# Cross-attention and feed-forward: four row tiles of the output projection moved into the last two attention batches

## The chip, the cores and the metric

The kernel runs on one core of one Trainium2 chip, in a single launch. The metric is the device time of that launch in microseconds (us). Matrix products run on TensorE (PE; its weight loads are listed as PEld), elementwise work on VectorE (DVE) and ScalarE (ACT), a few long sums on GpSimd (POOL), and SyncE (SP) issues all DMAs from one queue, in program order. Each engine runs its own instructions in order and waits on semaphores for the others.

## What is computed

```python
# x [16, 112, 1024], ctx [16, 375, 1024]; 32 query heads of 32, 8 key/value heads
q = (layernorm(x) @ Wq) per head;  k, v = (ctx @ Wk), (ctx @ Wv), each shared by 4 query heads
probs = softmax(q k^T / sqrt(32));  out = probs v, heads side by side   # [16, 112, 1024]
x = x + out @ Wo                                                      # output projection
g = layernorm(x) @ w1.T;  u = layernorm(x) @ w3.T                      # w1, w3 [3584, 1024], scaled per 128 x 128 block
x = x + (silu(g) * u) @ w2.T                                          # w2 [1024, 3584]
```

All products are made in split form: each operand is cut into a high and a low part, and three products (high x high, low x high or high x low, and the third of these) are added in PSUM (`split_product`, lines 84 to 86).

## The kernel before, in words

The program has four stages, each a block of its own, with a barrier of all engines between them: `queries()`, `attention()`, `mixing()` and the feed-forward `ffn()`.

`attention()` walks over 16 batches as a software pipeline. Body b does, at once: the transposes of the context of batch b+3 (`trans`), its key and value projections for batch b+2 (`proj`), the scores' maxima for batch b+1 (`score`: PE line 831 makes a 112 x 375 score block per head, DVE line 696 takes the maximum), and the attention proper of batch b (`attn`: PE line 907 makes transposed scores, ACT line 800 the exponentials, PE line 924 the products with v, POOL lines 645 and 649 the sums of the exponentials, PE line 816 their column sums, DVE line 678 the reciprocals, POOL line 656 the scaling). A body has 32 steps. Each engine goes through the steps in order; the tables `HEADS`, `KV_AT`, `T_STEP`, `PV`, `SUMS` and `INV` say what stands in which step. Transposed scores stand in steps 6 to 29, the products with v in 19 and 31, sums in 2 (of the batch before) and 22. The first four stages run out at different bodies: body 13 (B - 3) is the last that projects, body 14 (B - 2) has scores and attention only, body 15 (B - 1) attention only.

The negated maxima of a batch reach the transposed scores as two more rows of the operand `qst`: PE line 842 transposes them, DVE splits them, and SP stores the two rows with line 575. PE waits for them (`nm_loaded`) ahead of the first transposed scores, in step 6. SP's queue in body b holds, in this order: those two rows, the store of the attention result of batch b-1, context loads, K stores and the loads of the operands of batch b+2 (`load_stacks`, lines 613 and 616). In body 14 `load_wo` adds 32 DMAs of 128 KB, the projection's weights Wo.

`mixing()` works on 14 row tiles of 128 tokens. At its start ACT (line 1019) and DVE (line 90) split Wo into `m_w_h` and `m_w_l`, eight pieces each. Then for tile t: the tile's attention rows are loaded and split (ACT line 1002, DVE line 90), PE makes 2 x 8 split products of 512 columns (48 matmuls) into one pair of banks, DVE's `residual_norm` adds x, stores the sum and normalizes it (lines 1045 to 1061), and PE transposes the result (line 1103, eight transposes), one tile behind the products. ACT copies the transposed tiles out (line 1014), for tiles 7 to 13 into one of two buffers `xs` that SP stores (line 970). Beside them `Ahead` prepares the first weights of the feed-forward.

## Time and profile before

| | us |
|---|---|
| median of 3 runs | 2506.35 |
| lowest and highest of them | 2501.25, 2508.3 |
| span of the profiled execution | 2511.5 |
| PE busy in the span | 2424.5 (97%) |
| DVE busy | 1727.6 (69%) |
| ACT busy | 979.1 (39%) |
| POOL busy | 576.1 (23%) |

The profiled execution has no time of its own beside its span; the span is 5.2 us (0.2%) above the median of the runs. Times of instructions below are microseconds from the start of the span. A matmul's start and the next one's start are the measure of what it costs in a dense stretch, since they overlap. "PEclk" in a row of stretches is the granted clock as a share of 2.4 GHz: 1.00 is 2.4 GHz and 0.50 is 1.2 GHz. In the trace a product of plain fp32 operands (lines 816, 924) shows as two records each, so its counts are twice those of the program.

### The profile page before, as it was taken

What the parts mean: (1) busy time and instruction counts of PE and PEld (TensorE: products, weight loads), DVE (VectorE), ACT (ScalarE), POOL (GpSimd) and SP (SyncE); (2) the same over time, 40 slices, a digit from 0 to 9 for tenths busy, and PEclk for the clock granted to TensorE, in tenths of its full rate; (3) what the DMA queues carried; (4) which work ended last, traced back from release to release, by engine and by line L of the source; (5) the groups of instructions that cost most, each with busy time, mean ns of one, the idle gap of its engine ahead of it and who ended that gap; (6) DMA issues with size and microseconds to landing.
All of it is one profiled execution on the core that took longest, in us unless ns stands there. A gap on an engine that the chain in (4) does not pass through costs nothing.

```text
span 2511.5 us, 35414 instructions
## 1 busy us (share of the span) xinstructions
PE 2424.5 (97%) x12682; PEld 2069.3 (82%) x12682; DVE 1727.6 (69%) x2639; ACT 979.1 (39%) x1673; POOL 576.1 (23%) x305
## 2 busy tenths in 40 slices
PE   7998999999999699799999999999999989999999
PEld 7997878878876388699999988998899978888887
DVE  6425777777776446788888889898889874445442
ACT  3212445444454422444444445344443342323221
POOL 1000354454454400011111111332333320000000
PEclk9998999999998799899999999999999999999999
DMA  7534555455545345465655554666676687565652
GB/s 225 174 96 135 146 135 146 131 142 143 133 113 130 86 155 168 126 203 168 186 170 168 165 151 148 181 180 183 194 211 182 172 284 228 170 186 151 186 163 84
DMA packets 369146, 408.04 MB, mean 162 GB/s; under 512 B 125824, under 2 KB 324096, under 8 KB 359152
## 3 DMA queue, kind: packets, MB, share of 16 engines
q1 hardware_dynamic: 369008, 406.22, 56.7%
q8 instruction: 85, 1.39, 0.2%
q14 instruction: 53, 0.43, 0.1%
HBM read 252.99 MB, written 152.70 MB: 162 GB/s over the span
## 4 chain that ended last, share of the span: by engine, by line
PE 44%; DVE 9%; issue 3%; DMA 2%; ACT 0%; DVEq 0%; ACTq 0%
PE bank L84 15%; PE bank L85 15%; PE bank L86 15%; DVE g_WL L90 2%; DMA stash<-weight_scratch 2%; DVE g_su L1731 1%; DVE stash L1736 1%; DVE g_XL L90 1%; DVE stash L1228 1%; DVE stash L1226 1%; DVE xT L1723 1%; DVE stash L1225 1%; DVE stash L1249 0%; ACT g_XH L1659 0%; ACT g_WH L1198 0%
## 5 line engine op out<-in xcount | busy, mean ns | idle before, releaser
L84 PE MATMUL bank<-g_XH,g_WH 128*128 128x448 f32 (+1 forms) x2254 | 847.1, 376 | 30.2 <-DVE g_XL L90 15.9
L86 PE MATMUL bank<-g_XH,g_WL 128*128 128x448 f32 (+1 forms) x2254 | 845.0, 375 | 0.0
L85 PE MATMUL bank<-g_XL,g_WH 128*128 128x448 f32 (+1 forms) x2254 | 844.9, 375 | 0.0
L84 PEld LDWEIGHTS bank<-g_XH,g_WH 128*128 128x128 f32 x2254 | 424.5, 188 | 93.7 <-DVE g_WL L90 18.1
L86 PEld LDWEIGHTS bank<-g_XH,g_WL 128*128 128x128 f32 x2254 | 424.6, 188 | 55.3
L85 PEld LDWEIGHTS bank<-g_XL,g_WH 128*128 128x128 f32 x2254 | 424.7, 188 | 54.3
L90 DVE TENSOR_TENSOR g_WL<-stash,g_WH 128x512 fp32r<-128x512 f32 (+1 forms) x417 | 349.3, 841 | 75.8 <-ACT g_WH L1198 47.1
L1198 ACT ACTIVATE g_WH<-stash 128x512 fp32r<-128x512 f32 x392 | 241.7, 628 | 398.9 <-PE bank L86 245.1
L696 DVE TENSOR_REDUCE a_nm<-bank 112x1 f32<-112x375 f32 x512 | 264.9, 531 | 117.1 <-PE bank L831 113.8
L800 ACT ACTIVATE a_pr<-bank 125x448 f32<-125x448 f32 x384 | 204.0, 545 | 204.4 <-PE bank L907 150.8
L649 POOL TENSOR_TENSOR a_prsum<-a_pr 125x1792 f32<-125x1792 f32 x32 | 129.3, 4042 | 363.0 <-ACT a_pr L800 363.0
L1731 DVE TENSOR_TENSOR g_su<-bank,g_su 128x448 f32<-128x448 f32 x280 | 170.5, 609 | 37.2 <-PE bank L86 37.0
L831 PE MATMUL bank<-a_kst,a_qst 96*112 96x376 f32 x512 | 183.5, 368 | 5.4 <-DVE a_nm L696 2.5
L831 PEld LDWEIGHTS bank<-a_kst,a_qst 96*112 96x112 f32 x512 | 91.8, 180 | 71.3 <-DVE a_nm L696 34.2
L1609 POOL TENSOR_TENSOR g_Sh<-stash 128x448 f32<-128x448 f32 x28 | 39.1, 1398 | 474.1 <-DVE stash L1736 474.1
L907 PE MATMUL bank<-a_qst,a_kst 98*125 98x448 f32 x384 | 145.9, 390 | 0.0
L645 POOL TENSOR_TENSOR a_prsum<-a_prsum,a_pr 125x1792 f32<-125x1792 f32 x32 | 128.6, 4018 | 1.8
L678 DVE RECIPROCAL a_l<-a_l 128x112 f32<-128x112 f32 x128 | 106.7, 839 | 25.5 <-ACT a_l L754 25.5
L84 PE MATMUL bank<-a_w_h,a_cT_h 128*125 128x256 f32 x384 | 111.9, 291 | 0.0
L86 PE MATMUL bank<-a_w_h,a_cT_l 128*125 128x256 f32 x384 | 107.8, 281 | 0.0
L85 PE MATMUL bank<-a_w_l,a_cT_h 128*125 128x256 f32 x384 | 107.7, 281 | 0.0
L1398 ACT ACTIVATE g_WH<-stash 128x1792 fp32r<-128x1792 f32 x25 | 42.6, 1703 | 157.4 <-PE bank L86 146.3
(132 smaller groups left out, 3617.8 us busy)
## 6 DMA issues: line engine op xcount, KB each, us to landing
stash<-in_L_ffn_w SPq DMA_DIRECT2D x168, 256.0 KB, 5.2
weight_scratch<-stash SPq DMA_DIRECT2D x28, 1024.0 KB, 7.6
stash<-weight_scratch SPq DMA_DIRECT2D x28, 1024.0 KB, 5.4
h_scratch<-g_Sh SPq DMA_DIRECT2D x112, 224.0 KB, 2.8
down_scratch<-xT SPq DMA_DIRECT2D x98, 256.0 KB, 3.0
stash<-in_ctx SPq DMA_DIRECT2D x48, 500.0 KB
stash<-h_scratch SPq DMA_DIRECT2D x25, 896.0 KB, 6.4
a_qst<-q_scratch SPq DMA_DIRECT2D x96, 224.0 KB, 4.7
```

Of the source, the lines that this page charges most:

```text
L84: pe.matmul(acc, lh, rh, start=first, stop=False, skip_group_check=onto)
L85: pe.matmul(acc, lh, rl, start=False, stop=False, skip_group_check=onto)
L86: return pe.matmul(acc, ll, rh, start=False, stop=last, skip_group_check=onto)
L90: return nc.vector.tensor_tensor(dst, src, hi.bitcast(f32), ALU.subtract)
L645: pool.tensor_tensor(prsum[:], prsum[:], pr[0:CK, :, 2, :], ALU.add).then_inc(all_added, 1)
L649: pool.tensor_tensor(prsum[:], pr[0:CK, :, 0, :], pr[0:CK, :, 1, :], ALU.add).then_inc(two_added, 1)
L696: nc.vector.tensor_reduce(nm[:, 1 - par, h:h + 1], s_bank[h % 2][0:SQ, 0:SK], AX.X, ALU.max, negate=True).then_inc(max_done, 1)
L800: nc.scalar.activation(pr[0:CK, r, c, :], st_bank[u % 3][0:CK, 0:J * SQ], ACT.Exp, scale=SCALE).then_inc(exp_done, 1)
L831: pe.matmul(s_bank[h % 2][0:SQ, 0:SKP], qst[0:96, 1 - par, g, j * SQ:(j + 1) * SQ], kst[0:96, 1 - par, g, :], start=True, stop=True).then_ ...
L907: pe.matmul(st_bank[u % 3][0:CK, 0:J * SQ], kst[0:98, par, g * R + r, c * CK:(c + 1) * CK], qst[0:98, par, g * R + r, :], start=True, stop ...
L1198: nc.scalar.activation(WH[:, i, :, :], w_source(mi, i), ACT.Copy).then_inc(w_hi, 1)
L1731: nc.vector.tensor_tensor(su[:, slot, :], acc[mi % 2][:, 0:TB], su[:, other, :], ALU.add).then_inc(summed, 1)
```

## The change

The projection of tiles 0 to 3 is made inside bodies 14 and 15. Wo is loaded in two halves in body 13, one ahead of the K store and one after the last operand loads of that body; it is split piece by piece in steps 0 to 17 of body 14. A unit is the split product of one tile, one piece c of Wo and one half n of the columns: three matmuls of 512 columns. Tile 0's 16 units stand in eight steps of body 14, and the other 48 units are laid over steps 23 to 30 of body 14 (one each), all 32 steps of body 15 (one each), and behind body 15, four ahead of the last column sums and four after them. Results of tiles 0 to 3 are copied by ACT from PSUM into SBUF and wait there. In `mixing()` DVE begins with the residual and norm of these four tiles, PE with the products of tile 4. Accumulators rotate over three bank pairs there instead of one, and the transposes stand two tiles behind the products: tiles 0 and 1 after the products of tile 4, 2 and 3 after those of tile 5, then t - 2 after t, and the last three together at the end. Attention's and mixing's buffers are placed by hand at fixed addresses so that the Wo parts have room in both stages. In the last stage the residual loads of the second half share one semaphore, on which DVE waits in product i == 3.

```diff
+        def act_split_wo(c):
+            nc.scalar.wait_ge(wo_loaded[c // (KT // 2)], 16 * R * (KT // 2))
+            nc.scalar.activation(wo_h[:, c, :], stash[:, WO_ROWS[c], :], ACT.Copy
+                                 ).then_inc(wo_hi, 1)
+        def dve_split_wo(c):
+            nc.vector.wait_ge(wo_hi, c + 1)
+            to_lo(wo_l[:, c, :], stash[:, WO_ROWS[c], :], wo_h[:, c, :]).then_inc(wo_lo, 1)
+        def y_product(pe, acc, t, n, c):
+            cols = slice(n * FB, (n + 1) * FB)
+            last = split_product(pe, acc, (at_h[:, t % 2, c, :], at_l[:, t % 2, c, :]),
+                                 (wo_h[:, c, cols], wo_l[:, c, cols]), c == 0, c == KT - 1)
+            if c == KT - 1:
+                last.then_inc(y_made, 1)
...
+                WO_AT = dict(zip((0, 2, 4, 7, 9, 12, 15, 17), range(KT)))
+                EARLY_SPLIT = {(B - 2, 0): 0, (B - 2, 19): 1, (B - 1, 1): 2, (B - 1, 12): 3}
+                EARLY_COPY = {(B - 2, 22): 0, (B - 1, 9): 1, (B - 1, 25): 2}
+                EARLY_AT = {(B - 2, s + 3): [(0, c, n) for n in range(2)]
+                            for s, c in WO_AT.items()}
+                units = [(t, c, n) for t in range(1, EARLY) for c in range(KT) for n in range(2)]
...
+                def early_product(pe, t, c, n):
+                    if c == 0:
+                        pe.wait_ge(nm_lo, B - (t < 2))
+                        if t == 3:
+                            pe.wait_ge(early_copied, 2 * (t - 2) + n + 1)
+                        elif t == 1:
+                            pe.wait_ge(early_copied, n + 1)
+                        pe.wait_ge(at_lo, t + 1)
+                    if t == 0 and n == 0:
+                        pe.wait_ge(wo_lo, c + 1)
+                    y_product(pe, early_bank(t, n)[:, :], t, n, c)
...
-                            if isinstance(b, int) and b == B - 2:
+                            if isinstance(b, int) and b == B - 3:
                                 sp.wait_ge(t_done, NT * B)
-                                sp.wait_ge(v_moved, B)
-                                load_wo(sp)
+                                load_wo(sp, range(KT // 2))
+                                load_early(sp, 0)
...
                             if proj:
                                 load_stacks(i, par, b, 1)
+                            if isinstance(b, int) and b == B - 3:
+                                load_wo(sp, range(KT // 2, KT))
+                            if isinstance(b, int) and b == B - 2:
+                                for t in range(1, EARLY):
+                                    sp.wait_ge(wo_lo, t)
+                                    load_early(sp, t)
...
+            sets = bank[0:2], bank[4:6], bank[6:8]
+            TURN = {EARLY: (0, 1), EARLY + 1: (2, 3), NT_TOK - 1: (NT_TOK - 3, NT_TOK - 2)}
+            for t in range(EARLY + 2, NT_TOK - 1):
+                TURN[t] = (t - 2,)
...
+                    for t in range(EARLY, NT_TOK):
+                        products(t)
+                        for n in TURN[t]:
+                            transposes(n)
+                    transposes(NT_TOK - 1)
...
-                            nc.vector.wait_ge(d_y_loaded[1][t], 32 * len(rows(1, t)))
+                            nc.vector.wait_ge(d_y_loaded[1][t], 32 * sum(len(rows(1, k)) for k in range(MT)))
```

SP's queue from the last operand loads of body 13 to the first DMAs of body 14, before (613 and 616 are the operand loads, 575 the rows of maxima, 564 the store of the attention result, 151 Wo):

```order
L613 DMA a_kst<-k_scratch 32x4x376
L616 DMA a_qst<-q_scratch 32x4x448
L575 DMA a_qst<-a_nm_h 1x32x112
L575 DMA a_qst<-a_nm_l 1x32x112
L564 DMA attn_scratch<-a_o 128x4x112
L151 DMA stash<-in_L_xattn_Wo 32x1024 x32
L564 DMA attn_scratch<-a_o 128x4x112
```

The same place after the change (732 and 735 are the operand loads, 688 the rows of maxima, 677 the store, 182 Wo, 191 the attention rows of tiles 1 to 3):

```order
L732 DMA a_kst<-k_scratch 32x4x376
L735 DMA a_qst<-q_scratch 32x4x448
L182 DMA stash<-in_L_xattn_Wo 32x1024 x16
L688 DMA a_qst<-a_nm_h 1x32x112
L688 DMA a_qst<-a_nm_l 1x32x112
L677 DMA attn_scratch<-a_o 128x4x112 x2
L191 DMA stash<-attn_scratch 128x8x128 x3
```

Sixteen Wo loads now stand ahead of the two rows of maxima of batch 14; the other sixteen are in body 13, ahead of the K store, and not in this piece.

PE at the start of body 14, before (842 transposes the maxima, 831 makes a score block, 816 the column sums of batch 13, 907 is the first of the transposed scores):

```order
L842 MATMUL bank<-ident,a_nm 32x112
L831 MATMUL bank<-a_kst,a_qst 112x376 x2
L816 MATMUL bank<-a_prsum,a_ones 32x448 x4
L831 MATMUL bank<-a_kst,a_qst 112x376 x4
L907 MATMUL bank<-a_qst,a_kst 125x448
L831 MATMUL bank<-a_kst,a_qst 112x376
```

The same place after (978, 967 and 952 are those operations; 85 to 87 are one unit of tile 0, whose operands all lie in the buffer called arena):

```order
L978 MATMUL bank<-ident,stash 32x112
L967 MATMUL bank<-a_kst,a_qst 112x376 x2
L952 MATMUL bank<-a_prsum,a_ones 32x448 x4
L967 MATMUL bank<-a_kst,a_qst 112x376
L85 MATMUL bank<-arena 128x512
L86 MATMUL bank<-arena 128x512
L87 MATMUL bank<-arena 128x512
```

After the fourth score block of the batch two units follow, of which the first is shown; two more stand two steps later, still ahead of the first transposed scores.

## Rows read from the trace of the kernel before

**Rows 1.** The page's first line.
```profile
span 2511.5 us, 35414 instructions
```

**Rows 2.** Stretches of the span: length, busy time of each engine, granted clock, DMA share, GB/s.
```profile
790.00:794.00 4.00, 2.39 (x10) 0.69 (x11) 0.98 (x2) 0.18 (x1) 3.06 (x2) 0.62 0.81 157
794.00:808.00 14.00, 13.29 (x36) 7.99 (x39) 12.10 (x23) 6.88 (x13) 5.05 (x3) 0.50 0.44 113
854.00:863.00 9.00, 0.20 (x1) 0.23 (x2) 5.70 (x7) 3.88 (x5) 1.13 (x1) 0.50 0.25 71
867.00:1028.00 161.00, 160.70 (x757) 133.69 (x756) 88.31 (x175) 38.30 (x65) 7.12 (x13) 1.00 0.51 153
```

**Rows 3.** Who waited for whom, 780 to 862: total us, times, longest.
```profile
PEld bank L816 <- POOL a_prsum L645: 12.9, 4, 3.8
```

**Rows 4.** PE in order of time: start, us, what, count, idle time before.
```profile
788.67 0.26 PE L842 MATMUL bank<-ident,a_nm 112*32 112x112 f32 x1
...
795.88 0.57 PE L907 MATMUL bank<-a_qst,a_kst 98*125 98x448 f32 x1
...
821.82 0.27 PE L842 MATMUL bank<-ident,a_nm 112*32 112x112 f32 x1
...
852.07 1.43 PE L816 MATMUL bank<-a_prsum,a_ones 125*32 125x448 f32 x8 [2.62 <-POOL a_prsum L645]
862.80 0.76 PE L84 MATMUL bank<-m_w_h,m_a_h 128*128 128x512 f32 x1 [9.30 <-DVE m_w_l L90]
```

**Rows 5.** PE in order of time: what its instructions cost in dense stretches.
```profile
760.04 0.37 PE L907 MATMUL bank<-a_qst,a_kst 98*125 98x448 f32 x1
760.25 0.33 PE L831 MATMUL bank<-a_kst,a_qst 96*112 96x376 f32 x1
...
819.43 2.46 PE L924 MATMUL bank<-a_pr,stash 125*32 125x448 f32 x24
...
863.36 0.63 PE L85 MATMUL bank<-m_w_l,m_a_h 128*128 128x512 f32 x1
863.79 0.63 PE L86 MATMUL bank<-m_w_h,m_a_l 128*128 128x512 f32 x1
...
886.52 0.39 PE L86 MATMUL bank<-m_w_h,m_a_l 128*128 128x512 f32 x1
886.75 1.03 PE L1103 MATMUL bank<-ident,m_xn 128*128 128x128 f32 x8
887.74 0.47 PE L84 MATMUL bank<-m_w_h,m_a_h 128*128 128x512 f32 x1
```

**Rows 6.** Groups of DVE instructions, 788 to 862: busy us, mean ns of one, idle before.
```profile
L678 DVE RECIPROCAL a_l<-a_l 128x112 f32<-128x112 f32 x21 | 16.5, 823 | 25.5 <-ACT a_l L754 25.5
L696 DVE TENSOR_REDUCE a_nm<-bank 112x1 f32<-112x375 f32 x32 | 16.1, 529 | 10.5 <-PE bank L831 9.9
...
L90 DVE TENSOR_TENSOR m_w_l<-stash,m_w_h 128x1024 fp32r<-128x1024 f32 x1 | 1.2, 1218 | 0.0
```

**Rows 7.** SP's DMA issues in order of time: start, us of issuing, what, count.
```profile
790.11 1.58 SPq L575 DMA_DIRECT2D a_qst<-a_nm_l  x1
...
800.84 15.06 SPq L151 DMA_DIRECT2D stash<-in_L_xattn_Wo  x32
```

**Rows 8.** Two stretches in which DMAs run without a break (columns as in Rows 2).
```profile
787.00:793.00 6.00, 3.49 (x28) 1.02 (x20) 3.39 (x8) 0.54 (x1) 5.86 (x3) 0.83 1.01 214
802.00:821.00 19.00, 17.86 (x87) 8.11 (x90) 12.52 (x24) 9.80 (x20) 12.56 (x4) 0.75 0.99 228
```

**Rows 9.** PE at the end of mixing, in order of time.
```profile
1028.33 1.04 PE L1103 MATMUL bank<-ident,m_xn 128*128 128x128 f32 x8
```

**Rows 10.** SP at the end of mixing, in order of time.
```profile
1030.13 4.17 SPq L970 DMA_DIRECT2D x_scratch<-m_xs  x2
```

**Rows 11.** ACT at the start of the feed-forward, in order of time.
```profile
1037.77 1.70 ACT L1659 ACTIVATE g_XH<-xT 128x1792 fp32r<-128x1792 f32 x1 [4.01 <-PEq L956]
```

**Rows 12.** DMA issues by line, 858 to 1040: count, KB each, median us to landing.
```profile
x_scratch<-m_xs SPq DMA_DIRECT2D x7, 512.0 KB, 4.2
```

More of the change, by code:

```diff
@@ L928, in body @@
                                         last.then_inc(pv_done, 1)
+                                for unit in EARLY_AT.get((b, s), ()) if isinstance(b, int) else ():
+                                    early_product(pe, *unit)
                         each(pe, body)
+                        for unit in EARLY_END[:len(EARLY_END) // 2]:
+                            early_product(pe, *unit)
                         sums(B - 1, 1)
+                        for unit in EARLY_END[len(EARLY_END) // 2:]:
+                            early_product(pe, *unit)
@@ new lines, in mixing, with o_bank @@
+            t_done, t_out = s_("t_done"), s_("t_out")
+            t_bank = bank[2:4]
+            sets = bank[0:2], bank[4:6], bank[6:8]
+            TURN = {EARLY: (0, 1), EARLY + 1: (2, 3), NT_TOK - 1: (NT_TOK - 3, NT_TOK - 2)}
+            for t in range(EARLY + 2, NT_TOK - 1):
+                TURN[t] = (t - 2,)
+            assert sum(TURN.values(), ()) != () and sorted(sum(TURN.values(), ())) == list(
+                range(NT_TOK - 1))
+            def o_bank(t, n):
+                return sets[(t - EARLY) % 3][n]
@@ L1308, in ffn @@
                            + [su[:, :, :].rearrange("p k n -> p (k n)")[:, k * FB:(k + 1) * FB] for k in range(2)])
-                d_y_loaded = [[sem(f"d_y_loaded{r}{t}") for t in range(MT)] for r in range(2)]
+                d_y_loaded = [[sem(f"d_y_loaded{t}") for t in range(MT)], MT * [sem("d_y_rest_loaded")]]
                 d_a_loaded = [sem("d_a_loaded0"), sem("d_a_loaded1")]
```

421 lines of the change are left out of this document (233 added, 188 removed).

## The prediction, as put on record before the changed kernel ran

> **What bounds the kernel now.** I first read the page, whose span is the sum's own frame [rows 1]: PE is busy for 97% of it, so time can only come from stretches where PE waits or runs at the lower clock, or from PE work taken away. The change takes none away: it moves 4 x 48 matmuls. The stretches [rows 2] then show where PE is loose: bodies 14 and 15, from the transposed maxima of batch 14 at 788.67 to the last column sums, which end at 853.5, and the gap up to the first product of mixing at 862.80 [rows 4]. From 790 to 808 the granted clock is 0.62 and then 0.50, though PE counts as busy; in 854 to 863 PE does nothing. The waits say who holds PE in these bodies: POOL's sums of exponentials, 12.9 us in four waits [rows 3], and DVE's maxima. Mixing itself, 867 to 1028, is dense at the full clock, with DVE busy for 88 of 161 us [rows 2]: there PE is the bound. So products that move out of mixing save their full price there and fill looser time in bodies 14 and 15. The question is how much longer those get.
>
> **What PE's work costs.** In mixing a matmul of 512 columns starts 0.23 us after the one before it, at the half clock 0.43 [rows 5]. From the first product at 862.80 to the last transposes at 1028.33 [rows 4, 9] it is 165.5 us. A group of eight transposes takes 0.99 [rows 5]. With 12 such groups (about 10.8, as the next product begins under the end of one) and some 2 us for the start at the half clock, 14 x 48 matmuls come to 0.227 each, 10.9 a tile. A unit of three is 0.68. In attention a transposed score costs 0.21 [rows 5]; a score block has fewer columns and I take 0.17. The products with v of half a batch take 2.46 [rows 5], a round of column sums about 1 (it shows 1.43 at a lower clock [rows 4]).
>
> **Step A, the start of body 14.** Before, the first transposed scores begin at 795.88, 7.2 us behind the transposed maxima [rows 4]; they waited for the rows of maxima, whose second DMA had been issued at 790.11 and took 1.58 to issue [rows 7]. Now sixteen Wo loads stand between. SP issued 32 in 15.06 us [rows 7], so sixteen take 7.5, and SP comes to the rows at 796.5 rather than 789.6. The data queue behind them too: the operand loads keep the DMA engines busy from 787 to 793, and sixteen Wo loads, 2.1 MB, at 228 GB/s [rows 8] take 9.2 more, to about 802. Before, the first transposed scores began 2.9 us after the engines had been through what lay ahead at 793, so the rows' own flight is at most that; I take 2.0, and the wait ends at about 804.2. Queued behind them is all of PE from step 6 on, thus ACT's exponentials, POOL's sums, and DVE's maxima after the second next head. Bounds: if only the issue counts and the rows pass the Wo data, the wait ends at 796.5 + 1.1 + 2.0, say 800; if they wait for all of it and the flight is 2.9, at 805. I stay near the late end, since 790.11 to 795.88 shows rows that waited while other loads ran. PE is not idle all this time: the first four units at the half clock (12 x 0.43, 5.2 us) stand ahead of the wait, and by itself PE would come to step 6 at about 800.
> The Trainium skill (DMA: Bandwidth & Descriptors, section Queues, rings and completion order) says that each DMA engine takes the descriptors of a ring in order and that a completion count lands only after that engine's earlier writes. By that rule the rows do wait for their engine's part of the Wo data, and the sum stays at the late end; a queue without that order would give 4 us less. The trace agrees as far as it goes (the rows before landed after the operand loads), but no row shows small rows behind Wo loads.
>
> **Step B, the rest of body 14.** From step 6 on PE has 26 score blocks (4.4), 24 transposed scores (5.0), two products with v (4.9), a round of sums (1.0) and 20 units (13.6): 28.9 at the full clock. DVE has 26 maxima at 0.47 to 0.53, seven reciprocals at 0.8, and six splits of 1.2 [rows 6], some 26. Neither fits beside the other without loss, as a score block waits for the maximum two heads before it, and tile 0's units wait for the split of their piece of Wo: laid out step by step they hold each other up for about 4 us. PE starts at the half clock and regains the full one after a dense run, as at 862.80, where the half clock lasted about 3.5 us; that costs 2. So 35 us, and the maxima of batch 15 are transposed at 839.5 instead of 821.8: +17.7. Bounds: 29 if DVE hides, 41 if the clock stays low for half of it.
>
> **Step C, body 15 to the last column sums.** PE has 24 transposed scores (5.0), 32 units (21.8), the products with v (4.9), two rounds of sums (1.9), then four units (2.7) and the last sums (1.0): 37.3. POOL's four sums of 4 us now have a body of that length to hide in (before it was 31.7 long, 821.8 to 853.5), so I give 1.2 for waits left: 38.5. The last sums end at 878.0, +24.5.
>
> **Step D, into mixing.** Before, the first product came 9.3 after the last sums and waited for the first piece of Wo's low part [rows 4]. That split of 1.2 [rows 6] is gone from the path, the rest (copy, four reciprocals, scaling, barrier, the split of tile 4) is not: 8.1. The last four units and the copy of tile 3 lie under it. First product of tile 4 at 886.1, +23.3.
>
> **Step E, ten tiles instead of fourteen.** 10 x 10.9 for products, 11 groups of transposes up to the last product at 0.9 (9.9), 1.8 for the lower clock after the gap, as PE again has stood still, and 1.8 for what the new order adds: two pairs of transposes in a row that wait for ACT to empty a bank, and DVE, which has five norms to do before it can split tile 6. The last product ends at 886.1 + 122.5 = 1008.6, before at 1028.3: -19.7. So the eight splits of Wo (DVE 9 us) and 43.6 us of products leave mixing, and 24 come back in attention. DVE's four added norms there are covered by the products of tiles 4 and 5; without that cover they would cost at most 25 (88 us of DVE over 14 tiles, 6.3 each, splits and all [rows 2]).
>
> **Step F, the end of mixing.** Transposes of tiles 11 to 13 and two of their copies now come after the last product, and the copy of tile 12 needs the store of tile 10, which SP issues only behind the residual of tile 13. Before, SP issued the store of tile 12 at 1030.13, 1.8 after the last product, and that of 13 at the end of 4.17 [rows 10], 5.5 after it; the next block began 9.4 after it, at 1037.77 [rows 11]. Now: store of 10 at +1.8, landed at +6.0 by the median of 4.2 [rows 12], copy of 12, store of 11 landed at about +7.6, copy of 13 done at +8.8, its store, and the block 4.0 later at +12.9: +3.5. Bounds 0 and 6.
>
> The other edits (placement, results of tiles 0 to 3 kept in SBUF, one semaphore in the last stage, whose loads are issued many products before the wait) I take at nothing: 0 to 1.
>
> **Sum.** -19.7 + 3.5 = -16.2 against the span of 2511.5, which gives 2495.3. The median of the runs is 5.2 below that span; 2506.35 - 16.2 is about **2490**.
>
> **Rivals.**
> (1) *The rows of maxima are not late and DVE hides* (chance 0.25). For it: PE has 5 us of units to do ahead of the wait. Then A gives back 4 and B 4 to 6: gain 25, 2481. Against it: the issue alone is 7 us later.
> (2) *The gain is eaten, no change* (0.09). B at its upper bound (+6), C +4 as ACT and PE wait on each other around the products with v, F +2: gain about 4, 2502.
> (3) *The other side, slower: the clock stays at 1.2 GHz through body 14* (0.07). Rows 2 show 14 us at 0.50 with a PE that counts as busy for 13.3 of them: many small waits kept it low. If that held on with the units between, step B's 28.9 would be 58 dense at the half clock, 23 more than the 35 I took: 7 slower than before, 2513. It decides from about 32 of the 58 us at the low clock. Against it: a dense run at 863 ended the low clock within 4 us, and units of tile 0 come six matmuls at a time. The Trainium skill (TensorE: Matmul & The Clock Gate, section HAM oscillation) has it that waits between short bursts keep throwing the array back to the lower clock; by that rule this rival is what a chopped body 14 would do. The trace agrees in 794 to 808.
> (4) *The moved products fit entirely* (0.05): bodies 14 and 15 grow by 12 only, gain 29, 2477.
> The forecast itself has 0.54; its own range is 2483 to 2498.
>
> **How the numbers follow.** About 0.3% (7.5 us) is what a measurement of this kernel can tell from no change. Faster by more than that, below 2498.8: forecast, (1) and (4), less the forecast's upper edge, 0.83. Within it: 0.10. Slower: 0.07. The range leaves out the far ends of (2), (3) and (4): 2474 to 2504.
>
> **What would show it.** Right: in body 14 PE waits for the DMA of the second row of maxima and resumes 14 to 16 us after its transpose; bodies 14 and 15 take 51 and 38 us; the first product of mixing comes 8 us after the last sums; no PE wait over 1 us between the products of tiles 4 and 13; ACT waits for the x_scratch store of tile 10 at the end. Wrong: a granted clock of 0.5 beyond ten us of body 14; a PE wait on DVE's splits of Wo in each step; or transposes in mixing that wait for norms.

## The result, and the profile after

| | before | after |
|---|---|---|
| median of 20 runs each, us | 2504.08 | 2499.78 |
| lowest and highest, us | 2500.86, 2512.86 | 2493.15, 2510.62 |
| span of the profiled execution, us | 2511.5 | 2501.0 |

The ratio is 0.998, 95% interval 0.997 to 0.9989. The change gains about 4 us, a quarter of the 16 forecast. It is inside the full range of 2474 to 2504, which counted an eaten gain in at a chance of 0.09, but outside the forecast's own range of 2483 to 2498, and inside the bound of 0.3% that was to count as no change (the interval, from 20 runs each, still leaves out 1).

The stretches of the changed kernel, cut at the milestones that the steps of the prediction speak of (transposed maxima of batch 14, first transposed scores, transposed maxima of batch 15, last sums, first product of tile 4, last product, feed-forward; columns as in [rows 2]):

```profile
788.28:803.37 15.09, 7.95 (x29) 5.10 (x27) 11.50 (x14) 2.85 (x4) 5.41 (x2) 0.77 0.99 214
803.37:847.36 43.99, 37.15 (x165) 24.59 (x165) 29.50 (x39) 19.93 (x34) 17.88 (x5) 0.85 0.16 41
847.36:886.18 38.82, 38.58 (x210) 26.37 (x206) 9.28 (x12) 18.72 (x35) 21.07 (x8) 1.00 0.20 60
886.18:894.35 8.17, 2.95 (x12) 2.10 (x12) 4.26 (x6) 2.80 (x4) 1.13 (x1) 0.85 0.10 28
894.35:1018.70 124.35, 121.29 (x568) 100.83 (x569) 79.45 (x167) 31.59 (x58) 7.15 (x13) 0.98 0.60 176
1018.70:1035.33 16.63, 3.96 (x25) 3.15 (x24) 4.72 (x9) 5.06 (x7) 0.55 (x1) 0.69 0.70 219
```

The first two rows are body 14, the third is body 15 with what hangs on it. Together 247.05 us; before, from the same first milestone to the feed-forward's first product, 253.0. So the stretch that the change touches gained 6.0 us, where the sum had said 16.2. The feed-forward took 1469.8 us in the trace before and 1465.7 in this one. In traces of experiments that leave it untouched it took 1457.9 to 1468.5, so its difference is no effect that a single profile can show. I therefore judge steps by these milestones and kernels by their runs.

One row carries the miss. From 803.37 to 847.36 PE takes 43.99 us and is busy for 37.15 of them, at a mean granted clock of 0.85. Step B had 35 us. All else is within 2 us of its step. The clock was at 1.2 GHz in four pieces of that row, each of which begins behind a wait of PE and in all of which PE is busy throughout:

```profile
803.37:806.60 3.23, 3.23 (x8) 2.75 (x9) 0.55 (x1) 2.04 (x3) 0.00 (x0) 0.50 0.00 0
810.00:813.40 3.40, 3.40 (x10) 2.80 (x10) 2.83 (x6) 0.27 (x1) 0.00 (x0) 0.51 0.00 0
823.70:827.10 3.40, 3.40 (x14) 1.53 (x16) 3.40 (x1) 0.00 (x0) 3.19 (x1) 0.50 0.79 209
833.94:837.30 3.36, 3.36 (x13) 1.68 (x14) 1.71 (x4) 2.79 (x6) 0.00 (x0) 0.50 0.02 5
```

What PE waited for in body 14, in order of time (records of PE, idle time before in brackets; 967 score block, 1043 transposed scores, 952 column sums):

```profile
794.92 0.76 PE L85 MATMUL bank<-arena 128*128 128x512 f32 x1 [1.94 <-DVE arena L91]
...
803.37 0.74 PE L1043 MATMUL bank<-a_qst,a_kst 98*125 98x448 f32 x1 [2.67 <-DMA a_qst<-a_nm_l]
...
809.73 0.54 PE L85 MATMUL bank<-arena 128*128 128x512 f32 x1 [1.20 <-DVE arena L91]
...
817.01 0.51 PE L85 MATMUL bank<-arena 128*128 128x512 f32 x1 [0.49 <-DVE arena L91]
...
822.44 0.43 PE L967 MATMUL bank<-a_kst,a_qst 96*112 96x376 f32 x1 [2.53 <-DVE stash L818]
...
833.94 1.72 PE L952 MATMUL bank<-a_prsum,a_ones 125*32 125x448 f32 x8 [2.44 <-ACT a_o L874]
```

The second is the wait of step A. The others name DVE and ACT. What DVE did, splits of Wo and of attention rows (line 91; the last one shown is tile 1's) among its other work:

```profile
789.98 4.79 DVE L91 TENSOR_TENSOR arena<-stash,arena 128x1024 fp32r<-128x1024 f32 x2
795.61 1.21 DVE L91 TENSOR_TENSOR arena<-stash,arena 128x1024 fp32r<-128x1024 f32 x1
...
815.74 1.21 DVE L91 TENSOR_TENSOR arena<-stash,arena 128x1024 fp32r<-128x1024 f32 x1
...
819.35 2.58 DVE L91 TENSOR_TENSOR arena<-stash,arena 128x1024 fp32r<-128x1024 f32 x1
823.37 4.60 DVE L91 TENSOR_TENSOR arena<-stash,arena 128x1024 fp32r<-128x1024 f32 x1
...
832.97 1.23 DVE L91 TENSOR_TENSOR arena<-stash,arena 128x1024 fp32r<-128x1024 f32 x1 [3.22 <-ACT arena L218]
```

and POOL in the same time:

```profile
787.63 3.98 POOL L767 TENSOR_TENSOR a_prsum<-a_prsum,a_pr 125x1792 f32<-125x1792 f32 x1
791.57 2.12 POOL L778 TENSOR_TENSOR a_o<-a_o,a_l 128x448 f32<-128x448 f32 x1
816.10 4.74 POOL L771 TENSOR_TENSOR a_prsum<-a_pr 125x1792 f32<-125x1792 f32 x1 [22.41 <-ACT a_pr L926]
820.80 2.12 POOL L778 TENSOR_TENSOR a_o<-a_o,a_l 128x448 f32<-128x448 f32 x1
822.88 4.00 POOL L767 TENSOR_TENSOR a_prsum<-a_prsum,a_pr 125x1792 f32<-125x1792 f32 x1
```

A split is 1.2 us [rows 6]. The one begun at 823.37 stands beside a POOL sum that runs from 822.88 to 826.88, and it ends at 827.97, 1.09 after it: nearly all of it was done after POOL had finished. The one of 819.35 met the sum of 816.10, which ended at 820.84, and ended at 821.93, again 1.09 later. The pair begun at 789.98 ends at 794.77, and POOL's scaling takes 2.12 between them. The scaling took 1.13 in e6 below, where no split was near. And the POOL sum of 816.10, which began inside the split of 815.74, took 4.74 where the next body's took 4.06. The two engines take turns, whole instructions at a time. The Trainium skill (SBUF — State Buffer, section "SBUF: two separate sides") says so: a DVE operation with two SBUF inputs and a GpSimd operation that reads SBUF hold a shared port pair exclusively, and "the other fully blocks". The trace agrees: each time the split has 1.09 us left to run when POOL ends. That rule spoke against this change, and the prediction had not weighed it.

In mixing PE waits little. The longest wait among the tiles and that before the last transposes (1240 are the transposes):

```profile
924.41 1.07 PE L1240 MATMUL bank<-ident,m_xn 128*128 128x128 f32 x8 [2.71 <-ACT xT L1160]
...
1024.96 1.84 PE L1240 MATMUL bank<-ident,m_xn 128*128 128x128 f32 x8 [3.75 <-ACT m_xs L1160]
```

Back to body 14: ACT's wait of 3.48 us, which stands behind the last of PE's, comes from SP's queue (677 stores the attention result, 191 loads the attention rows of tiles 1 to 3):

```profile
797.11 0.57 SPq L688 DMA_DIRECT2D a_qst<-a_nm_h  x1
797.72 0.58 SPq L688 DMA_DIRECT2D a_qst<-a_nm_l  x1
798.35 25.00 SPq L677 DMA_DIRECT2D attn_scratch<-a_o  x2
823.46 3.01 SPq L191 DMA_DIRECT2D stash<-attn_scratch  x3
```

The second of the two stores waits for POOL's scaling of 820.80, which stands behind a POOL sum. The loads of tiles 1 to 3 stand behind that store, ACT's split of tile 1 (831.88) waits for its load, and behind the split stands the copy for which PE waits at 833.94.

### The profile page after: what moved, and what is told of

Read it like the earlier page. It is cut to its first block, busy times and chain, and to the rows that moved or that the text cites. A ratio compares the mean times of both kernels' runs of the same rounds, so it can differ in the third digit from the quotient of the medians.

```text
span 2501.0 us, 35430 instructions
## 1 busy us (share of the span) xinstructions
PE 2414.3 (97%) x12682; PEld 2069.0 (83%) x12682; DVE 1734.4 (69%) x2639; ACT 983.5 (39%) x1681; POOL 580.0 (23%) x305
## 4 chain that ended last, share of the span: by engine, by line
PE 50%; DVE 5%; issue 2%; DMA 1%; ACT 0%; DVEq 0%; ACTq 0%
PE bank L85 17%; PE bank L87 17%; PE bank L86 17%; DVE g_XL L91 1%; DVE g_WL L91 1%; DMA stash<-weight_scratch 1%; DVE g_su L1861 1%; DVE stash L1866 1%; DVE stash L1358 0%; DVE stash L1356 0%; DVE xT L1853 0%; DVE stash L1355 0%; DVE stash L1379 0%; ACT g_XH L1789 0%; ACT g_WH L1328 0%
## 5 line engine op out<-in xcount | busy, mean ns | idle before, releaser
L91 DVE TENSOR_TENSOR g_WL<-stash,g_WH 128x512 fp32r<-128x512 f32 (+1 forms) x417 | 348.1, 838 | 73.7 <-ACT g_WH L1328 44.6
L818 DVE TENSOR_REDUCE stash<-bank 112x1 f32<-112x375 f32 x512 | 265.3, 532 | 119.4 <-PE bank L967 116.6
L85 PE MATMUL bank<-arena 128*125 128x256 f32 (+2 forms) x864 | 294.0, 340 | 12.4 <-DVE arena L91 12.4
L86 PE MATMUL bank<-arena 128*125 128x256 f32 (+2 forms) x864 | 284.6, 329 | 0.0
L87 PE MATMUL bank<-arena 128*125 128x256 f32 (+2 forms) x864 | 284.1, 329 | 0.0
L1861 DVE TENSOR_TENSOR g_su<-bank,g_su 128x448 f32<-128x448 f32 x280 | 170.4, 609 | 38.5 <-PE bank L87 38.5
L85 PEld LDWEIGHTS bank<-arena 128*128 128x128 f32 (+1 forms) x864 | 164.9, 191 | 32.1 <-DVE arena L91 12.4
L87 PEld LDWEIGHTS bank<-arena 128*128 128x128 f32 (+1 forms) x864 | 164.0, 190 | 9.8
L86 PEld LDWEIGHTS bank<-arena 128*128 128x128 f32 (+1 forms) x864 | 165.3, 191 | 7.7
```

Source lines behind the costliest of these rows:

```text
L85: pe.matmul(acc, lh, rh, start=first, stop=False, skip_group_check=onto)
L86: pe.matmul(acc, lh, rl, start=False, stop=False, skip_group_check=onto)
L87: return pe.matmul(acc, ll, rh, start=False, stop=last, skip_group_check=onto)
L91: return nc.vector.tensor_tensor(dst, src, hi.bitcast(f32), ALU.subtract)
L818: nc.vector.tensor_reduce(nm[:, 1 - par, h:h + 1], s_bank[h % 2][0:SQ, 0:SK], AX.X, ALU.max, negate=True).then_inc(max_done, 1)
L1861: nc.vector.tensor_tensor(su[:, slot, :], acc[mi % 2][:, 0:TB], su[:, other, :], ALU.add).then_inc(summed, 1)
```

## The experiments

Each is compared with the kernel before, run on the same chip in the same rounds; e1 to e4, e5 to e8 and e9 with e10 were three such series on three chips. The table has the milestones of each trace: from the transposed maxima of batch 14 (T14, its place in the span) to the first transposed scores (A), from there to the transposed maxima of batch 15 (B), the whole of body 14, on to the end of the last sums (C), tiles 4 to 13 (E), last product to feed-forward (tail), and from T14 to the feed-forward. The gap D was 8.2 us in all of them. What a trace can tell is seen where the code is the same: T14 lies between 788.2 and 790.5 in after, e2, e3, e4 and e7, whose code is the same up to there, and E of one kernel was 124.0 in e9 and 125.7 in its second trace (e11 below).

| kernel | T14 | A | B | body 14 | C | E | tail | T14 to ffn | median, us (runs) | ratio, 95% interval |
|---|---|---|---|---|---|---|---|---|---|---|
| after | 788.3 | 15.1 | 44.0 | 59.1 | 38.8 | 124.4 | 16.6 | 247.1 | 2499.78 (20) | 0.998, 0.997-0.9989 |
| e1_wo13 | 791.5 | 8.6 | 43.6 | 52.2 | 38.9 | 123.9 | 16.8 | 240.0 | 2498.88 (5) | 0.9952, 0.993-0.9974 |
| e2_loads_first | 789.4 | 15.8 | 40.1 | 55.9 | 38.9 | 124.1 | 16.7 | 243.8 | 2493.6 (4) | 0.995, 0.9933-0.9968 |
| e3_pool_quarter | 790.5 | 15.4 | 40.1 | 55.5 | 38.9 | 124.2 | 16.5 | 243.2 | 2498.11 (6) | 0.9972, 0.9955-0.9988 |
| e4_one_matmul | 788.2 | 15.6 | 38.6 | 54.2 | 34.9 | 125.6 | 16.7 | 239.5 | 2491.11 (4) | 0.9936, 0.9919-0.9953 |
| e5_wo_mid | 790.5 | 12.3 | 39.8 | 52.1 | 38.8 | 124.1 | 16.3 | 239.5 | 2497.0 (10) | 0.9968, 0.9953-0.9983 |
| e6_splits_ahead | 788.5 | 12.5 | 39.7 | 52.2 | 38.8 | 124.0 | 16.3 | 239.6 | 2494.98 (8) | 0.9952, 0.9936-0.9969 |
| e7_order_end | 788.5 | 15.5 | 43.3 | 58.8 | 38.8 | 125.7 | 15.1 | 246.5 | 2497.39 (12) | 0.9965, 0.995-0.998 |
| e8_all_four | 788.6 | 12.4 | 39.7 | 52.1 | 38.8 | 124.2 | 14.6 | 237.9 | 2487.37 (6) | 0.993, 0.9911-0.9949 |
| e9_split_between | 788.7 | 12.3 | 36.4 | 48.7 | 38.8 | 124.0 | 15.1 | 234.8 | 2492.74 (6) | 0.9945, 0.9926-0.9964 |
| e10_units_behind | 789.4 | 10.7 | 39.3 | 50.0 | 38.9 | 125.4 | 14.5 | 237.0 | 2493.18 (6) | 0.9944, 0.9924-0.9963 |

**e1_wo13**: all 32 Wo loads in body 13, ahead of its K store.

```diff
-                                load_wo(sp, range(KT // 2))
+                                load_wo(sp, range(KT))
...
-                            if isinstance(b, int) and b == B - 3:
-                                load_wo(sp, range(KT // 2, KT))
```

> All 32 Wo loads stand in body 13, ahead of the K store, so the rows of maxima of batch 14 are first in SP's queue again. In the changed kernel body 14 (from one transposition of maxima to the next) takes 59.1 us, of which 15.1 pass until the first transposed scores. Theory (the time of body 14 is lost later, at DVE splits that run against POOL's sums, and at ACT's wait for the attention rows of tile 1): the first transposed scores begin 12 to 13 us after the transposition, body 14 takes 55 to 58, the kernel gains 1 to 3 us. Rival (the late rows throw PE off the full clock for the whole body): body 14 falls to 51 or less, gain 7 or more. If the K store is late for the operands of batch 15, scores wait for a_kst in body 14 and nothing is gained.

The rows of maxima no longer wait behind Wo (first transposed scores at 8.6 us instead of 15.1), and body 14 is 6.9 us shorter. All of that is in A: B stays at 43.6. T14 itself came 3.2 us later. Of these 2.5 are the edit's: from the transposed maxima of batch 13 to those of batch 14 it took 76.2 us instead of 73.7, as PE waited 2.19 us for the operands of the scores, which now stood behind the Wo loads. So the column T14 to ffn flatters e1 by 2.5 us. Neither expectation fits: A fell by more than the theory had it, and body 14 did not reach the rival's 51.

**e2_loads_first**: the attention rows of tiles 1 to 3 are issued ahead of the store of batch 13's second half.

```diff
+                            if isinstance(b, int) and b == B - 2:
+                                for t in range(1, EARLY):
+                                    sp.wait_ge(wo_lo, t)
+                                    load_early(sp, t)
                             if attn and not (isinstance(b, int) and b == 0):
                                 store(b - 1, 1)
```

> SP issues the attention rows of tiles 1 to 3 ahead of the store of batch 13's second half, which waits for POOL. Theory: ACT's wait of 3.5 us for the attention rows goes, and with it PE's wait of 2.4 for the copy of the products with v; body 14 takes 54 to 57 instead of 59.1, the kernel gains 2 to 5 us. Rival (PE and DVE hold each other up and this wait lies beside it): body 14 stays within 1 us.

PE's column sums begin at 833.39 with no wait, and B is 3.9 us shorter. The order of SP's queue was one part of the loss. Body 14 came to 55.9, inside the theory's 54 to 57.

**e3_pool_quarter**: in body 14 POOL sums the exponentials of one of the four head groups only; the other three are left out.

```diff
+                            part = slice(0, 1 if isinstance(b, int) and b == B - 2 else R)
...
-                                pool.tensor_tensor(prsum[:], pr[0:CK, :, 0, :], pr[0:CK, :, 1, :],
+                                pool.tensor_tensor(prsum[:, part, :], pr[0:CK, part, 0, :], pr[0:CK, part, 1, :],
```

> POOL's four sums of exponentials of batch 14 are made on one of four head groups (the rest is left out), about 1 us each instead of 4. Theory (DVE's splits, which read two SBUF operands, stand still while POOL works on SBUF): the splits that took 2.6 and 4.6 us come back to 1.2, body 14 takes 53 to 56 instead of 59.1. Rival (the splits are slow for another reason, such as DMA traffic or the rows' place): they stay at 2.6 and 4.6 us, and body 14 changes by the sums alone, 1 us or less.

DVE's last two splits of body 14, which took 2.58 and 4.60 us, in e3:

```profile
821.06 1.21 DVE L91 TENSOR_TENSOR arena<-stash,arena 128x1024 fp32r<-128x1024 f32 x1
823.71 1.21 DVE L91 TENSOR_TENSOR arena<-stash,arena 128x1024 fp32r<-128x1024 f32 x1
```

DVE's own work is the same. Body 14 came to 55.5, inside the theory's 53 to 56, and B is 3.9 us shorter: PE's wait for a maximum at 822.44 went from 2.53 to 1.16, its waits in B from 6.7 to 4.6, and its busy time from 37.15 to 35.26. A shorter POOL sum could also have helped through the scaling and SP's queue; e9 below keeps POOL's work whole.

**e4_one_matmul**: the moved units make high x high alone; their other two products are left out.

```diff
-                    y_product(pe, early_bank(t, n)[:, :], t, n, c)
+                    last = pe.matmul(early_bank(t, n)[:, :], at_h[:, t % 2, c, :],
+                                     wo_h[:, c, cols], start=c == 0, stop=c == KT - 1)
```

> Each unit of the four early tiles makes the high x high product alone, one matmul instead of three (the other two products are left out). That takes 11 us of PE work at the full clock out of body 14 and 14.5 out of body 15, 3.6 behind it. If body 14 is held by DVE, POOL and ACT (theory), it shrinks by 3 to 7 us, to 52 to 56, while body 15 shrinks to 29 to 32 by where POOL's sums begin to hold it. If PE's work is the bound (rival), body 14 shrinks by 11 or more, to 48 or less.

The first transposed scores come at 15.6 here too, behind a wait of 5.46 us instead of 2.67, so the rows set that time and not PE's units. 20 units lose 40 matmuls in B, 9.2 us at the 0.23 of [rows 5], and B gives back 5.4. The 36 units in C lose 72, 16.6 us, and C gives back 3.9: without them POOL's sums hold PE again, as in the kernel before [rows 3] (e4's waits from 788 to 890; 956 makes the column sums):

```profile
PEld bank L956 <- POOL a_prsum L771: 10.9, 4, 3.7
```

PE in 800 to 822 was busy for 15.05 of 22 us at a granted clock of 0.50 (third column from the right):

```profile
800.00:822.00 22.00, 15.05 (x37) 10.71 (x38) 15.84 (x22) 11.13 (x17) 8.09 (x3) 0.50 0.14 32
```

So PE's own work alone isn't what sets B: 3.8 of the 9.2 us taken away did not come back, and the clock over B was 0.65 instead of 0.85, which by itself makes what is left take longer. The moved products partly fill waits that are there without them, which is the part of the plan that worked. C came to 34.9, where 29 to 32 had been expected of body 15 alone.

**e5_wo_mid**: the second half of Wo is issued between the operand loads of body 13's two head groups.

```diff
                                 load_stacks(i, par, b, 0)
+                            if isinstance(b, int) and b == B - 3:
+                                load_wo(sp, range(KT // 2, KT))
```

> The second half of Wo is issued between the operand loads of body 13's two head groups, still in body 13 but ahead of the rows of maxima by the loads of a whole group. In e1_wo13, with all of Wo ahead of the K store, the wait for the rows went and body 14 took 52.2 us instead of 59.1, but the transposed maxima came 3 us later. Theory (late rows cost body 14 about 7 us, the three late us were K store and operand loads behind all of Wo): first transposed scores about 8 to 9 us after the transposed maxima, which stay at 788.3; body 14 52 us; from transposed maxima to the feed-forward 240 us instead of 247; the kernel 7 us faster than the changed kernel, about 2493. Rival (the DMA engines are full there, and whatever is loaded in body 13 delays the second group's operands): the first transposed scores 8 to 9 us after the maxima, but those 3 us later again, and the kernel at 2496 to 2499.

Body 14 came to 52.1 as expected, in another way: the first transposed scores come at 12.3, not at 8 to 9. They have no wait on the rows; what stands ahead of them is the first units, which wait 1.94 us for the split beside POOL and then run at the half clock. A gave 2.8 and B 4.2. The 4.2 are clock alone: PE's waits inside B are 6.75 us, as before the edit (6.66), but B has one stretch at 1.2 GHz instead of four, and PE is busy for 32.82 us instead of 37.15 with the same work (the row is B of e5, columns as above):

```profile
802.71:842.54 39.83, 32.82 (x167) 21.73 (x166) 30.01 (x41) 19.49 (x34) 17.89 (x5) 0.96 0.18 46
```

T14 came 2.2 us later than in the changed kernel, as the rival had it, but body 13 is only 0.4 longer (74.1), and e3 was as late without this edit. The median of the runs fell by less than the trace says (2497.0 where 2493 was expected, inside the rival's 2496 to 2499).

**e6_splits_ahead**: e5's edit, e2's edit, and the splits of Wo and of tile 1 moved ahead of their units.

```diff
-                WO_AT = dict(zip((0, 2, 4, 7, 9, 12, 15, 17), range(KT)))
-                EARLY_SPLIT = {(B - 2, 0): 0, (B - 2, 19): 1, (B - 1, 1): 2, (B - 1, 12): 3}
+                WO_AT = dict(zip((0, 1, 2, 4, 5, 7, 8, 10), range(KT)))
+                EARLY_SPLIT = {(B - 2, 0): 0, (B - 2, 12): 1, (B - 1, 1): 2, (B - 1, 12): 3}
...
-                            for s, c in WO_AT.items()}
+                            for s, c in zip((0, 2, 4, 7, 9, 12, 15, 17), range(KT))}
```

> Three edits at once: Wo's second half as in e5_wo_mid; the attention rows of tiles 1 to 3 issued ahead of the store of batch 13's second half as in e2_loads_first; and the splits of Wo at steps 0, 1, 2, 4, 5, 7, 8, 10 instead of 0, 2, 4, 7, 9, 12, 15, 17 (tile 1's split at 12 instead of 19) while the units stay where they are, so that no unit waits for the split of its step and most splits come before POOL's sums of body 14. Theory (what made the rest of body 14 44 us instead of 35 is splits that stand still beside POOL, PE waiting for them, and the late attention rows): no PE wait on DVE's splits over 0.5 us, no wait on a_o, splits 1.2 us except beside body 13's last POOL sum; body 14 44 to 48 us in all; maxima to feed-forward 233 to 237; kernel about 2487 to 2490. Rival (PE's own work at the granted clock of 0.78 to 0.93 and the score blocks' wait on maxima set the length, and the stretched splits hide): body 14 49 to 52 us, no less than e5_wo_mid by more than the 3 of e2_loads_first, kernel 2490 to 2494.

Both missed in part. The waits on splits and on the copy are gone from B, and body 14 is no shorter than with e5's edit alone, as the rival had it, though not for its reason. DVE and POOL of e6 show where the time went:

```profile
811.34 4.61 DVE L91 TENSOR_TENSOR arena<-stash,arena 128x1024 fp32r<-128x1024 f32 x1
```

```profile
810.86 4.01 POOL L771 TENSOR_TENSOR a_prsum<-a_pr 125x1792 f32<-125x1792 f32 x1 [16.92 <-ACT a_pr L926]
```

```profile
816.55 0.40 PE L967 MATMUL bank<-a_kst,a_qst 96*112 96x376 f32 x1 [3.06 <-DVE stash L818]
```

In B the splits of Wo no longer stand beside a POOL sum. But tile 1's split, which had run free at 832.97 in the changed kernel, was moved beside a POOL sum with them, and behind it DVE had the maximum for which PE waited.

**e7_order_end**: mixing only. SP issues the store of transposed tile t - 3 ahead of its wait for the residual of tile t, and ACT copies a transposed tile out ahead of the split at tile 5.

```diff
+                        if t - 3 >= MT:
+                            store_xT(t - 3)
                         sp.wait_ge(y_done, 2 * t + 2)
...
-                        if EARLY + 2 <= t + 1 < NT_TOK:
+                        if t > EARLY + 1 and t + 1 < NT_TOK:
                             split_attention(t + 1)
                         for n in TURN[t]:
                             out_x(n)
+                            if t == EARLY + 1 and n == TURN[t][0]:
+                                split_attention(t + 1)
```

> Two edits in mixing alone, bodies untouched: SP issues the store of transposed tile t - 3 ahead of its wait for the residual of tile t, and ACT copies the first transposed tile out before it splits the next attention tile at tile 5. Theory (step F's 3.3 us is SP's order: the store of tile 10 stands behind the residual of tile 13; the 2.7 us wait of the transposes of tile 3 is ACT's order): PE's wait of 3.75 us ahead of the last transposes goes to under 1, last product to feed-forward 13 to 14 us instead of 16.6, mixing's dense part 122 instead of 124.4, maxima to feed-forward 242 instead of 247, bodies 14 and 15 unchanged at 59 and 39; kernel about 2495. Rival (another chain, the norms and the last store with the barrier, ends the stage): the wait on the buffer goes but the tail stays at 16 to 16.6, and the kernel gains less than 2.5 us.

Neither fits whole, and the rival comes nearer. PE's wait ahead of the last transposes went from 3.75 to 1.09, the tail only from 16.6 to 15.1 (13 to 14 and 16 to 16.6 had been expected), because ACT's wait for a store moved on to the copy of tile 13, the last two rows of ACT in mixing and the first in the feed-forward:

```profile
1022.07 1.08 ACT L1160 ACTIVATE m_xs<-bank 128x512 f32<-128x512 f32 x2 [0.38 <-PE bank L1242]
1026.01 1.08 ACT L1160 ACTIVATE m_xs<-bank 128x512 f32<-128x512 f32 x2 [2.85 <-DMA x_scratch<-m_xs]
1031.09 1.70 ACT L1791 ACTIVATE g_XH<-xT 128x1792 fp32r<-128x1792 f32 x1 [3.99 <-PEq L1101]
```

With two buffers and three tiles left at the end, one store is still waited for in this order. The wait of 2.71 us at tile 5 went to 0.34, and a wait of 1.79 for DVE's split of tile 6, which ACT now makes later, came in its place; E took 125.7. The 1.3 us more are not shown to be the edit's: with the same mixing code E took 124.2 in e8 and 125.6 in e12, behind waits of 1.68 and 2.00 at that place. In e7 and e12 the clock then went to 1.2 GHz for about 3 us, in e8 it did not.

**e8_all_four**: e6 and e7 together.

> The edits of e6_splits_ahead and of e7_order_end together. If the losses add, from maxima to feed-forward it takes the 247 us of the changed kernel less what the two saved alone, 229 to 233 us by the theories, and the kernel takes 2483 to 2487 us, 0.992 of the kernel before. If they do not add (the mixing stage is bound by another chain once it starts earlier), the sum falls short by more than 2 us.

From T14 to the feed-forward 237.9 us. The savings of e6 (7.5) and e7 (0.6) would give 239.0, and the 1.1 us below that is no more than E differs by between traces of one kernel. So they add, and little of what was hoped for is in them, as body 14 is still at 52.1.

**e9_split_between**: one number against e8, so that tile 1's split falls behind the POOL sum and not into it. The work of every engine is the same.

```diff
-                EARLY_SPLIT = {(B - 2, 0): 0, (B - 2, 12): 1, (B - 1, 1): 2, (B - 1, 12): 3}
+                EARLY_SPLIT = {(B - 2, 0): 0, (B - 2, 15): 1, (B - 1, 1): 2, (B - 1, 12): 3}
```

> One number against e8_all_four: the split of tile 1's attention rows stands at step 15 of body 14 instead of 12. In e8 DVE began it at 811.34, 0.5 us into a POOL sum of 4.01 us, it took 4.62 us instead of 1.2, and PE stood 3.07 us in front of a score block; the work of every engine is the same in both. Theory (the two cannot use SBUF at once): DVE comes to it after that sum has ended, it takes 1.2 us, PE's wait of 3.07 goes, the granted clock of 0.73 behind that wait rises, and body 14 shrinks from 52.1 to 47 to 49 us; from transposed maxima to the feed-forward 233 to 235 us instead of 237.9; kernel about 2484. Rival (DVE is simply full between 800 and 812, it was busy for 12.00 of 12 us there, and the long split is an effect of how it is recorded): the wait moves to another score block and body 14 stays at 51 to 52.

DVE and POOL of e9:

```profile
811.97 0.84 DVE L800 RECIPROCAL a_l<-a_l 128x112 f32<-128x112 f32 x1
...
814.18 1.82 DVE L91 TENSOR_TENSOR arena<-stash,arena 128x1024 fp32r<-128x1024 f32 x1
```

```profile
810.87 4.04 POOL L771 TENSOR_TENSOR a_prsum<-a_pr 125x1792 f32<-125x1792 f32 x1 [16.79 <-ACT a_pr L926]
814.87 2.12 POOL L778 TENSOR_TENSOR a_o<-a_o,a_l 128x448 f32<-128x448 f32 x1
```

The split overlaps the sum by 0.7 us and is 0.6 longer than 1.2, and body 14 falls from 52.1 to 48.7. PE's wait for the maximum behind it went from 3.07 to 1.77, and the stretch at 1.2 GHz after it from 6.4 us to about 3.5. DVE was as full as before (11.94 of 12 us in 800 to 812), so the rival falls. The reciprocal, which reads one operand, takes its usual 0.84 in the middle of the same sum: only the split stands still. B is now 36.4, PE busy for 32.48 of it at a granted clock of 0.95. The median of the runs did not follow, so I ran both once more side by side.

**e11_split_between_again** and **e12_all_four_again**: the kernels of e9 and e8.

> The kernel of e9_split_between once more, on the same chip and in the same rounds as that of e8_all_four, because e9's body 14 was 3.4 us shorter in the trace and its ratio to the kernel before, taken on another chip than e8's, was not smaller (0.9945 against 0.993, with intervals that overlap). Theory (the 3.4 us are real, and the feed-forward behind them, 1458 to 1469 us in traces of unchanged code, hides them): its median lies 2.5 to 3.5 us under that of e12_all_four_again. Rival (time saved ahead of the feed-forward is given back in it, as its loads then start against the same weights): the two medians agree within 1 us.

> The kernel of e8_all_four once more, beside e11_split_between_again: body 14 again 52 us against 48.7 us there; the kernel at 0.993 of the one before, 2.5 to 3.5 us above e11 by the theory, equal within 1 us by the rival.

e11: 2486.6 us (2486.05 to 2491.04, 6 runs), ratio 0.9926, 0.991 to 0.9941. e12: 2493.46 us (2490.99 to 2496.09, 6 runs), ratio 0.9949, 0.9934 to 0.9964. Both were run on the chip of e8; e9 had been on another. Body 14 took 48.7 and 50.8 in their traces, T14 to feed-forward 236.0 and 238.4. B agrees better: 36.4 in both traces of the one, 39.7 and 39.5 in those of the other. So e11 is 6.9 us faster here, where e9 was 5.4 slower than e8: neither theory fits both. The kernel of e8 itself gave 2487.37 and 2493.46 on one chip, so medians of six runs from different series are not comparable to 6 us, and the side by side comparison, e11 against e12, is the fairer one; it was made once. Over 12 runs each the means are 2489.9 and 2490.8. That the split's place shortens body 14 is shown by the traces (2.1 and 3.4 us); that it shortens the kernel is not. By all four ratios either version is 0.5 to 0.7% faster than the kernel before; against the changed kernel, which was not run beside them, it is some 10 us.

**e10_units_behind**: against e9, the units of the first pieces of Wo go behind the first transposed scores.

```diff
-                            for s, c in zip((0, 2, 4, 7, 9, 12, 15, 17), range(KT))}
+                            for s, c in zip((4, 5, 6, 7, 9, 12, 15, 17), range(KT))}
```

> Against e9_split_between: the six products of tile 0's first piece and those of its second, four units in steps 3 and 5 ahead of the first transposed scores, go to steps 7 and 8 (and the third piece's from 7 to 9). Question: with the second half of Wo out of the way, do the rows of maxima still hold PE, or only these four units at the half clock behind a split of DVE? Theory (the units): the first transposed scores come 8 to 9 us after the transposed maxima instead of 12.4, but the 5 us of units follow later at the same price or at the higher clock, and body 14 keeps its length within 2 us or gains up to 2. Rival (the rows hold PE until 800): the first transposed scores stay at 12 us, PE stands still before them, and body 14 gets 3 to 5 us longer.

The first transposed scores come at 10.7, behind score blocks that wait 2.30, 0.94 and 0.94 us for maxima, not for the rows; body 14 is 1.3 us longer than e9's. With the second half of Wo out of the way the rows hold nothing; DVE does, with the pair of splits that takes turns with POOL ahead of its maxima.

## Why the prediction missed

- **Step A was right.** It forecast the wait to end at 804.2, 15.5 us behind the transposed maxima; it ended 15.1 behind, on the second row of maxima, and until 803.37 the DMA share was 0.99. The second row had been issued at 797.72, so it did wait for the Wo data ahead of it, which the rows before had not been able to show. e1, e5 and e10 show that the wait goes when the Wo loads stand elsewhere. It cost less than the step made it look: with the rows on time PE comes to the first transposed scores only 2.8 us earlier in e5, and in e1 6.5 earlier for a body 13 that is 2.5 longer, since splits, units at the half clock and maxima stand there too.
- **Step B failed**, in both of its terms for loss: "laid out step by step they hold each other up for about 4 us" and "that costs 2". It forecast 35 us and took 44.0, outside its upper bound of 41, too.
  The first term: PE's waits in B are 6.7 us (1.20, 0.49, 2.53 and 2.44), 2.7 more. The split of 1.2 us, read from a place where POOL stood still [rows 6], was taken for six splits, two of which ran beside POOL's sums at 2.58 and 4.60; and the loads of tiles 1 to 3 were taken for free although they stand in SP's queue behind a store that waits for POOL.
  The second term is the larger miss. The clock was at 1.2 GHz for 13.4 us of B, with PE busy throughout; half of that, 6.7 us, is my estimate of what it cost, where 2 had been allowed for one such stretch at the start. There were four, each behind a wait (2.67 at the end of A, then 1.20, 2.53 and 2.44). The prediction's own sign of being wrong, a clock of 0.5 beyond ten us of body 14, came true: another 6.7 us stand in A, from 793 to 799.7. The two terms make 7.4 of the 9.0 us missed; 1.6 are left over.
  Taken away one at a time, the queue's order gave 3.9 (e2), POOL's sums 3.9 (e3), the rows and Wo loads 4.2 in B (e5, all of it clock). With queue, rows and the splits beside POOL mended, B is 36.4 (e9), 1.4 above the step's 35. So its count of work was about right. How the 9 us divide between the three causes is open: they overlap, since a wait costs its own length and, in some cases, the clock behind it. With the wait for the rows gone (e5), the stretch behind it is gone; of the other three waits, which e5 still has, one was followed by a stretch at 1.2 GHz instead of three, and why is not shown.
- **Steps C and D were right**: 38.8 for 38.5, 8.2 for 8.1. POOL's sums held PE for 0.24 us in body 15.
- **Step E** was 1.9 short: 124.4 for 122.5. The waits of the first pairs of transposes on ACT are 2.71 and 0.34, more than the 1.8 for all of the new order, and against the sign "no PE wait over 1 us" between these tiles. DVE's five norms were covered.
- **Step F was right**: 3.3 for 3.5, by the named wait (3.75 us before the last transposes, on ACT's buffer). e7 shows that the wait is two buffers for three tiles, not the place of the first store.
- The sum: -6.0 by the trace for -16.2; B and A together +8.3, E +1.9, C and D +0.4, F -0.2, which with rounding is the 10.2 missing. (B and A together are 0.3 less than 9.0 - 0.4 because 804.2 + 35 is 839.2, where the step wrote 839.5.) The runs gained 4.3.
- **Rivals.** (2), the gain is eaten, is what happened, at a chance of 0.09; its B (+6) had the right place, its C and F did not come. (3), slower through the clock, was right in kind and wrong in size: from 803 to 847 the clock was 0.85, not 0.5. With two thirds of the units' matmuls left out it was 0.50 for 22 us (e4), so the units helped to keep it up. Its "many small waits" are not in the rows it leans on: between 794 and 808 the trace before has one wait of PE, 0.33 us, and a clock of 0.50 all the same. Its "about 32 of the 58 us" does not follow from the step either: 2 us of loss are in the 35 already, so 16.2 more need about 36 us at the low clock. (1) and (4) needed a B without loss.

## What to carry to other kernels

Before an elementwise operation is moved to another place, look at what the neighbouring engines run there: its duration holds only beside the same company, and a DVE operation with two SBUF operands waits for all that is left of a POOL sum that it meets. Where a step is moved, follow its loads through the issuing queue to the last entry ahead of them, and ask what that entry waits for. Look at the clock behind each wait as well: here it cost about as much as the waits. And when a mended stall gains nothing, look at what was moved along with it: in e6 a split that had run free met a POOL sum.

## What the hardware showed that I had not expected

- A DVE operation with two SBUF operands and a POOL operation stand still for each other, whole instructions at a time: 1.2 us became 2.58 and 4.60, and POOL's 1.13 became 2.12. A reciprocal of one operand in the same sum kept its 0.84, and a maximum read from PSUM took 0.55.
- PE's waits in B were 6.7 us both in the changed kernel and in e5, and the time at 1.2 GHz was 13.4 us in the one and about 3 in the other: 4.2 us of difference without a wait of difference.
- Medians of six runs of one kernel differed by 6 us between series, even on one chip (2487.37 and 2493.46), while its traces agreed to 0.2 us on B. A few us in a 2500 us kernel are read from milestones in traces, and told as such.
